# Layer 0's batches and heads written out without loops, and the experts' rows scattered by choice and token during the blocks

## The chip, the cores and the metric

The kernel runs on one core of a Trainium2 chip. The metric is device time in microseconds, the median of several executions of the same program.

## The reference

Two adaLN layers work on x of 4 batches x 1024 tokens x 256 features, in float32. Each sublayer has the form x = x + gate * f(layernorm(x) * (1 + scale) + shift), with gate, scale and shift from a small matrix product per batch.

Layer 0's f is first an attention with 16 heads of 16 features, whose keys are in effect convolved over three neighbouring positions and across heads before the softmax, and then a feed-forward part with squared ReLU and a count of spikes. Layer 1's f is first a causal linear attention, and then a mixture of eight experts, of which each token takes two:

```python
logits = xf @ Wg
top_w, top_i = jax.lax.top_k(logits, TOP_K)          # TOP_K = 2
top_w = jax.nn.softmax(top_w, axis=-1)
one_hot = jax.nn.one_hot(top_i, E, dtype=xf.dtype)
combine = jnp.einsum('nk,nke->ne', top_w, one_hot)
h = jnp.einsum('nc,ech->enh', xf, W1)
g = jnp.einsum('nc,ech->enh', xf, W2)
y = jnp.einsum('enh,ehc->enc', jax.nn.silu(h) * g, W3)
out = jnp.einsum('enc,ne->nc', y, combine)
```

## The kernel before

The order of the work is written by hand, one program per engine, joined by semaphores. In the names, an index (k, s, b, h) is that of the block, the buffer, the batch or the head. TensorE's inputs are split into a high half (`_hi`, rounded, made by ScalarE) and a low half (`_lo`, the rest, made by VectorE or GpSimd), and three products of halves make one of float32.

**Layer 0.** Each engine but SyncE walks over the four batches in a hardware loop (`pe.Fori(0, B)` L1165, `act.Fori` L1481, `dve.Fori` L2045, `pool.Fori` L679). A batch has 16 heads, a head 8 tiles of 128 queries. Heads 0 and 1 are written out, then a second loop, `Fori(0, 2) as part`, runs twice over a body of six heads (L1173, L1505, L2070), and the last two heads are written out again. GpSimd has a loop of its own over pairs of heads (L684). For each head ahead GpSimd adds two taps of the keys' convolution (`convolve_keys`, L634, its arithmetic at L644 and L646), makes the keys' low half (`split_keys`, L652, its arithmetic at L656) and splits V into three bf16 parts (`split_v`, L659, last step L668). Per tile TensorE computes scores (`score_tile`, L844), VectorE takes the maximum (L1627, L1629), ScalarE the exponential (L1260) and the high half of the probabilities (L1264), VectorE their low half (`probs_lo`, L1638), SyncE transposes both by DMA (`transpose_probs`, L479), TensorE multiplies with V (`times_v`, L859, L860) and VectorE sums the parts (`sums`, L1645). In a batch's last two heads VectorE also computes the layer norm of the next batch (`next_norm`, L1655), TensorE transposes it, and `project_qkv(b + 1, range(4))` projects its keys (L1178, L821). This is done behind the last batch as well, with batch 0's data again, because the loop's body is one. Beside the transposes SyncE stores a tile of zeros for each of the first 288 tiles (L481): they clear the DRAM scratch of routed rows.

**The middle.** Eight groups of 512 tokens go through layer 0's output projection and feed-forward part and layer 1's attention. For each batch, `choose` (L1832) finds the two largest logits of every token, and `find_places` (L1866) their weights (into `weight_all`) and the row of each in a DRAM scratch where every expert has a region. GpSimd then scatters the tokens' normed rows (`H3`) with 16 indirect DMAs (L708). `block_table` (L1909) lists for 39 blocks of 256 rows which expert and which rows they take. It also turns the tokens' places into positions in the blocks' output (`place_u`, L1944 to L1955).

**The expert blocks.** SyncE fetches for each block W1 and W2 (L519), the rows (L527) and W3 (L533), and stores the result of four blocks before (`store_block`, L537). ScalarE makes the high halves. GpSimd makes the low halves of W3 (L723) and of W1 and W2 (L717), in the order of `block_split`. TensorE transposes the rows (L1104), and computes hidden columns in four parts (`block_features`, L1093 to L1095) two parts ahead of the output (`block_output`). Between them stand ScalarE's SiLU (L1429), VectorE's gating (`hidden`, L1968), ScalarE's high half, and VectorE's low half (L1973). VectorE copies the finished rows out of PSUM (`keep_rows`, L1980).

**The end.** When all rows are stored, GpSimd gathers them back for each of the 32 tiles of tokens, two indirect DMAs a tile (L749) into a ring of eight, ScalarE weighs the first (`weigh_first`, L1468), VectorE the second and adds (L2012), multiplies with the gate (L2015) and adds to the residual (`combine`, L2017). SyncE stores the output by 512 tokens (L590). The residual had been loaded at the start of the blocks (L574).

Of the kernel before, what the change touches and what calls it, by code (L numbers as in the profile page):

```python
# [16 lines left out]
P = 128  # L17
# [26 lines left out]
def adaln_two_layer_kernel(nc, query, Wq0, bq0, Wk0, bk0, Wv0, bv0, Wo0, bo0, conv_w, conv_b, W_fc, W_proj, c0, wmod0,  # L44
# [11 lines left out]
    G = 2  # L56
# [22 lines left out]
    BLANKS = ROWS // P  # L79
    assert ROWS % P == 0 and BLANKS <= B * H0 * S // P  # L80

    mod_rows_dram = nc.dram_tensor("mod_rows_scratch", (2, B, NMOD), F32, kind="Internal").ap()
    routed_dram = nc.dram_tensor("routed_rows_scratch", (ROWS, E), F32, kind="Internal").ap()
    expert_dram = nc.dram_tensor("expert_rows_scratch", (NBK * BLK, E), F32, kind="Internal").ap()
# [3 lines left out]
    with ExitStack() as ctx:  # L88
# [63 lines left out]
        weight_all = sb("weight_all", [P, B, TOP * T])  # L152
# [9 lines left out]
        arena = sb("arena", [P, 64 * KB])  # L162
# [14 lines left out]
        MODA = MOD[:, :, :, :].rearrange("p l m e -> p (l m) e")[:, 0:2 * (B + 1), :].rearrange(  # L177
# [44 lines left out]
        XB = [at(k, TG, E, space=arena) for k in (56, 60, 0, 4)]  # L222
        EM = at(8, C, 4, P, space=arena)
        NB = at(12, TG, E, space=arena)
        H3 = [at(16 + 4 * i, TG, E, space=arena) for i in range(4)]
        hT3 = at(32, C, GT, space=arena)
        MODV = [MOD[:, :, :, :], at(36, 2 * 6, E, space=arena).rearrange("p (l m) e -> p l m e", l=2)]
        AL = [at(48 + 4 * i, TG, E, space=arena) for i in range(2)]
# [11 lines left out]
        blank = KV[0][:, :, :].rearrange("p c n -> p (c n)")  # L240

# [3 lines left out]
        xrow = [at(24 + 2 * s, 2, E) for s in range(2)]  # L245
        yrow = [at(28 + 2 * s, 2, E) for s in range(2)]
        silu = [at(32 + i, BLK) for i in range(2)]
# [9 lines left out]
        blocks_of = at(34, NX, NX)  # L257
        nblk = at(34.5, NX)
        upto = at(34.75, NX)
        past = at(35, NBK, NX)  # L260
        past_rows = at(36.5, NBK, NX)
        table_f = at(38, 2, NBK)
        table = at(38.5, 2, NBK).bitcast(I32)
        place_u = at(39, B * TOP * T).bitcast(U32)
        past1 = at(40, NBK)
        first1 = at(40.25, NBK)
        spots2 = at(40.5, B * TOP * T)
        shift = at(41, NX - 1, B * TOP * T)

        RING = 8  # L270
        Yg = at(0, RING * TOP, E)
        weighed = [at(16 + i, E) for i in range(2)]
# [130 lines left out]
        s_ys = [sem(f"s_ys{s}") for s in range(2)]  # L403
        s_yg = [sem(f"s_yg{i}") for i in range(RING)]
        s_half = sem("s_half")
# [38 lines left out]
        def _(sp):  # L444
# [28 lines left out]
            def transpose_probs(t):  # L473
# [6 lines left out]
                if t < BLANKS:  # L480
                    sp.dma_start(routed_dram[t * P:(t + 1) * P, :], blank).then_inc(s_blank, 16)  # L481

            def attention_batch(b):

                sp.wait_ge(s_hT0_ps, (b + 1) * G * C)
                for g in range(G):
                    load_batch((b + 1) % B, g)
# [1625 lines left out]
```

## Time and profile before

| | |
|---|---|
| runs, median (lowest to highest) | 3231.16 us (3230.64 to 3233.43), 3 runs |
| the profiled execution's own time | 3231.75 us |
| its span, first to last instruction | 3230.0 us |
| mean granted TensorE clock | 0.946 |
| TensorE matmul, weight load | busy 88%, 68% of the span |
| VectorE, ScalarE, GpSimd | busy 70%, 62%, 62% |
| instructions | 59927 |
| time by engine in the chain that ended last | GpSimd's queue 34%, GpSimd 15%, TensorE 26%, "issue" 14%, VectorE 5%, ScalarE 3% |

All times below are of one profiled execution and counted from its first instruction. The profile names TensorE PE (its weight loads PEld), VectorE DVE, ScalarE ACT, GpSimd POOL and SyncE SP; L844 is line 844 of the kernel. A row gives the start, the duration, the engine, line and operation, output and inputs, and in brackets how long the engine had been idle and what ended that. "issue" as a releaser means that the engine waited for nothing that the profile shows. A line that belongs to a helper (L1190, ScalarE's copy) stands for many uses, so the tile's name has to be read with it. A row of windows gives the busy time of TensorE, its weight load, VectorE, ScalarE and GpSimd with the number of instructions, then the granted clock, the mean busy share of the DMA engines and what they moved.

### The profile page before, as it was taken

To read this page: it belongs to the slowest core of one execution; us is meant where nothing else is said; L and a number is where in the kernel's file an instruction comes from. 1 tells how busy PE (TensorE), PEld (TensorE's weight loads), DVE (VectorE), ACT (ScalarE), POOL (GpSimd) and SP (SyncE) were. 2 spreads that over 40 slices of the span, in tenths; PEclk is the share of its full clock that TensorE was granted. 3 is DMA by queue.
4 is the path that set the end of the run, shared out by engine and by line. 5 is a ranking of instruction groups with operands and counts; after the bars stand their busy time and mean duration, and the time that the engine had idled before them with its cause. 6 is when DMAs were issued, how large, how long until landed. Compare 5 with 4: busy or idle time off the path is not lost.

```text
span 3230.0 us, 59927 instructions
## 1 busy us (share of the span) xinstructions
PE 2849.3 (88%) x20536; PEld 2208.8 (68%) x20536; DVE 2273.9 (70%) x4088; ACT 1995.9 (62%) x2645; POOL 1997.1 (62%) x1363
## 2 busy tenths in 40 slices
PE   7999998999998999998999996888898985599980
PEld 4777776777776777776777774555566664599980
DVE  4787887787886887886887883677766675355544
ACT  4787875787875887875887862444342332466651
POOL 2998991998982998973998960111221203677766
PEclk9999999999999999999999998999998997799995
DMA  4999996999996998985898984001010001777754
GB/s 148 181 197 185 199 197 130 189 199 182 197 195 126 197 169 147 158 153 112 157 157 149 158 148 122 7 20 40 32 54 1 33 7 43 251 232 230 232 159 148
DMA packets 1214545, 455.47 MB, mean 141 GB/s; under 512 B 1077024, under 2 KB 1187384, under 8 KB 1214272
## 3 DMA queue, kind: packets, MB, share of 16 engines
q1 hardware_dynamic: 1207136, 434.02, 64.7%
q0 software_dynamic: 7136, 17.90, 1.7%
q8 instruction: 161, 2.64, 0.3%
q14 instruction: 112, 0.92, 0.1%
HBM read 114.37 MB, written 68.99 MB: 57 GB/s over the span
## 4 chain that ended last, share of the span: by engine, by line
POOLq 34%; PE 26%; POOL 15%; issue 14%; DVE 5%; ACT 3%; DMA 1%; DVEq 1%; SPq 1%; ACTq 0%
POOLq L650 18%; POOLq L645 11%; POOL split L656 6%; POOL work L644 5%; PE pv_bank L940 3%; POOLq L663 3%; PE score_c L952 3%; PE pv_bank L997 2%; PE score_c L1014 2%; PE pv_bank L1093 1%; POOL work L749 1%; PE score_b L1093 1%; PE score_b L1094 1%; PE score_b L1095 1%; PE pv_bank L1095 1%
## 5 line engine op out<-in xcount | busy, mean ns | idle before, releaser
L844 PE MATMUL score_a<-split 128*128 128x512 f32 x2064 | 524.8, 404 | 36.8 <-issue 13.5
L844 PE MATMUL score_b<-split 128*128 128x512 f32 x2064 | 514.5, 398 | 18.8 <-POOL split L656 11.5
L844 PE MATMUL score_c<-split 128*128 128x512 f32 x2016 | 508.0, 401 | 24.1 <-POOL split L656 20.1
L644 POOL TENSOR_SCALAR work<-work,filt_h 128x1024 f32<-128x1024 f32 x180 | 512.9, 2849 | 10.2 <-issue 10.2
L844 PEld LDWEIGHTS score_a<-split 128*128 128x128 f32 x2064 | 380.7, 191 | 116.9 <-issue 37.4
L698 POOL TENSOR_TENSOR work<-work,bqkvu_row 128x1024 f32<-128x1024 f32 x32 | 77.6, 2424 | 600.9 <-ACT work L1190 600.9
L844 PEld LDWEIGHTS score_b<-split 128*128 128x128 f32 x2064 | 374.7, 188 | 94.1 <-issue 13.5
L844 PEld LDWEIGHTS score_c<-split 128*128 128x128 f32 x2016 | 369.6, 190 | 98.2 <-issue 17.3
L859 PEld LDWEIGHTS pv_bank<-V_head,arena 128*128 128x128 f16 x4096 | 227.7, 96 | 134.3 <-issue 131.4
L646 POOL TENSOR_TENSOR hT<-hT,work 128x1024 f32<-128x1024 f32 x128 | 306.4, 2394 | 14.1 <-issue 0.2
L859 PE MATMUL pv_bank<-V_head,arena 128*128 128x49 bf16 x4096 | 281.8, 186 | 2.0 <-DMA arena<-work 1.9
L646 POOL TENSOR_TENSOR Hn<-Hn,work 128x1024 f32<-128x1024 f32 x112 | 268.3, 2396 | 12.4
L1627 DVE TENSOR_REDUCE neg_max<-score_a 128x1 f32<-128x1024 f32 x172 | 210.5, 1224 | 91.7 <-PE score_a L844 91.2
L1260 ACT ACTIVATE score_a<-score_a,exp_bias 128x1024 f32<-128x1024 f32 x172 | 187.0, 1087 | 141.4 <-DVE exp_bias L1629 137.1
L860 PE MATMUL pv_bank<-V_head,arena 128*128 128x33 bf16 x4096 | 271.8, 178 | 0.0
L1627 DVE TENSOR_REDUCE neg_max<-score_c 128x1 f32<-128x1024 f32 x168 | 205.7, 1224 | 86.8 <-PE score_c L844 85.7
L1627 DVE TENSOR_REDUCE neg_max<-score_b 128x1 f32<-128x1024 f32 x172 | 210.4, 1223 | 75.5 <-PE score_b L844 74.4
L1260 ACT ACTIVATE score_c<-score_c,exp_bias 128x1024 f32<-128x1024 f32 x168 | 182.7, 1088 | 108.1 <-DVE exp_bias L1629 103.6
L1260 ACT ACTIVATE score_b<-score_b,exp_bias 128x1024 f32<-128x1024 f32 x172 | 187.0, 1087 | 98.9 <-DVE exp_bias L1629 94.3
L860 PEld LDWEIGHTS pv_bank<-V_head,arena 128*128 128x128 f16 x4096 | 232.0, 96 | 1.5 <-issue 1.3
L1638 DVE SCALAR_TENSOR_TENSOR work<-score_b,work 128x1024 f16<-128x1024 f32 x172 | 208.6, 1213 | 18.8 <-issue 18.5
L632 POOL TENSOR_TENSOR pool_tick<-ident 128x1 f32<-128x1 f32 x245 | 48.1, 196 | 275.4 <-DVE work L2063 247.4
(307 smaller groups left out, 6641.0 us busy)
## 6 DMA issues: line engine op xcount, KB each, us to landing
work<-in_L_ffn_W_dram SPq DMA_DIRECT2D x117, 512.0 KB, 4.6
routed_rows_scratch<-KV SPq DMA_DIRECT2D x288, 128.0 KB, 2.8
work<-routed_rows_scratch SPq DMA_DIRECT2D x39, 256.0 KB, 4.1
expert_rows_scratch<-work SPq DMA_DIRECT2D x39, 256.0 KB, 4.1
arena<-work SPq DMA_TRANSPOSE x512, 4.4
X<-in_L_attn_query_dram SPq DMA_DIRECT2D x10, 512.0 KB, 6.7
heads_scratch<-work SPq DMA_DIRECT2D x4, 1024.0 KB, 5.4
arena<-heads_scratch SPq DMA_DIRECT2D x8, 512.0 KB, 3.8
```

The lines of the kernel that those rows point to most:

```text
L644: nc.gpsimd.tensor_scalar(tap, K_raw[:, c, t:t + S], filt_h[i][:, c, t:t + 1], None, ALU.mult)
L645: nc.gpsimd.drain()
L646: last = nc.gpsimd.tensor_tensor(Kt[i][:, c, :], Kt[i][:, c, :], tap_mid if t == 1 and c == 0 else tap, ALU.add)
L650: nc.gpsimd.drain()
L656: nc.gpsimd.tensor_tensor(Kt_lo[i][:, c, :], Kt[i][:, c, :], Kt_hi[i][:, c, :].bitcast(F32), ALU.subtract).then_inc(s_kt_lo, 1)
L663: nc.gpsimd.drain()
L844: last = mm(scores[lt % 3][:, ks], w[:, c, q], k[i][:, c, ks], start=(c == 0 and w is Q_hi and k is Kt_hi), stop=(c == C - 1 and w is Q_lo))
L859: mm(pv, PT_hi[r][:, kt, :], V_head[i][:, kt, :], start=(kt == 0), stop=False)
L860: last = mm(pv[:, 0:VW - D0], PT_lo[r][:, kt, :], V_head[i][:, kt, 0:VW - D0], start=False, stop=(kt == T - 1))
L1260: nc.scalar.activation(ps, ps, ACT.Exp, bias=exp_bias[:, qt % 2:qt % 2 + 1]).then_inc(s_exp, 1)
L1627: V_.tensor_reduce(neg_max[:, i:i + 1], scores[lt % 3][:, :], AX, ALU.max, negate=True)
L1638: V_.scalar_tensor_tensor(out=P_lo[r], in0=scores[lt % 3][:, :], scalar=PSCALE, in1=P_hi[r], op0=ALU.mult, op1=ALU.subtract).then_inc(s_p_ ...
```

## The change

Layer 0: the loops over batches and over `part` of TensorE, ScalarE and VectorE become ordinary Python loops, so that all of their instructions stand in the program one behind another. GpSimd's loops stay. With constants for the batch, the last batch leaves out the norm, the transposes and the key projection of a next one.

Experts: each routed row grows from 256 to 260 floats. The four behind it are the token's number, the first weight, the second less the first, and the number of the expert chosen first (from which a block tells whether it serves a row as first or second choice). `row_targets` on VectorE works out, for the 256 rows of a block, the target row (choice * 4096 + token) and the weight. `keep_rows` multiplies with the weight as it copies out of PSUM. GpSimd scatters the rows with two indirect DMAs a block into a scratch of results. At the end SyncE loads both choices of 512 tokens at a time, in order and with plain DMAs, and VectorE adds, gates and adds to the residual. W3's low half moves from GpSimd to VectorE, and the computation of `place_u`, the gathers and `weigh_first` go. The blank rows come from a tile of their own, 260 wide.

```diff
@@ layer 0, TensorE (ScalarE and VectorE alike; GpSimd's loops are not touched)
-            with pe.Fori(0, B) as b:
+            for b in range(B):
                 project_qkv(b, range(4, 12))
...
-                with pe.Fori(0, 2) as part:
+                for part in range(2):
                     for k in range(SPAN):
                         attention_head(b, part * SPAN + (2 + k), 2 + k)
                 for h in range(H0 - 2, H0):
                     attention_head(b, h, h)
-                project_qkv(b + 1, range(4))
+                if b < B - 1:
+                    project_qkv(b + 1, range(4))
@@ VectorE, attention_head
-                next_stats, last_head = hs == H0 - 2, hs == H0 - 1
+                next_stats, last_head = hs == H0 - 2 and b < B - 1, hs == H0 - 1
...
-                    if last_head:
+                    if last_head and b < B - 1:
                         next_norm(b, qt)
@@ SyncE, blank rows
-                    sp.dma_start(routed_dram[t * P:(t + 1) * P, :], blank).then_inc(s_blank, 16)
+                    sp.dma_start(routed_dram[t * P:(t + 1) * P, :], blank[:, t % 2, :]).then_inc(s_blank, 16)
@@ SyncE, block_rows
                 if wait:
                     sp.wait_ge(s_xt, k - 1)
+                    sp.wait_ge(s_meta, k - 1)
@@ SyncE, the end (store_block is gone)
+            sp.wait_ge(s_added, 32 * NBK)
+            for n in range(NG):
+                for k, rows in enumerate((Y1, Y2)):
+                    first = k * B * S + n * GT
+                    sp.dma_start(rows[n // G][:, n % G * TG:(n % G + 1) * TG, :],
+                                 results_dram[first:first + GT, :].rearrange("(t p) e -> p t e", p=P)
+                                 ).then_inc(s_results[n], 16)
@@ GpSimd, blocks
+            def send_rows(k, s, after):
+                if after:
+                    pool.wait_ge(s_w12_lo, 2 * k + 6)
+                    pool.wait_ge(s_added, 32 * k)
+                pool.wait_ge(s_yo, k + 1)
+                tick(2)
+                for t in range(2):
+                    nc.gpsimd.indirect_dma_start(results_dram[:, :], bass.IndirectOffsetOnAxis(to_row[:, s, t:t + 1], 0),
+                                                 yrow[s][:, t, :], None).then_inc(s_added, 16)
+
+            def block_split(k, s, send, after):
+                if send:
+                    send_rows(k - 1, 1 - s, after)
+                for i in range(2):
+                    weights_lo(k + 2, s, i)
...
+            for k in range(NBK - 3, NBK):
+                nc.gpsimd.drain()
+                pool.wait_ge(s_added, 32 * k)
+                send_rows(k, k % 2, False)
@@ VectorE, choose and find_places
+                for g in range(G):
+                    meta, tiles = routed[(b * G + g) % 4], slice(g * TG, (g + 1) * TG)
+                    V_.tensor_scalar(meta[:, :, E + 3:E + 4], top[:, 4, tiles].unsqueeze(2), -1.0, float(NX), ALU.mult, ALU.add)
+                    V_.tensor_scalar(meta[:, :, E:E + 1], own_row[:, tiles].unsqueeze(2), float(b * S), None, ALU.add)
...
+                for g in range(G):
+                    meta, tiles = routed[(b * G + g) % 4], slice(g * TG, (g + 1) * TG)
+                    first_w = weights[:, tiles].unsqueeze(2)
+                    V_.tensor_scalar(meta[:, :, E + 1:E + 2], first_w, 1.0, None, ALU.mult)
+                    V_.tensor_tensor(meta[:, :, E + 2:E + 3], weights[:, T + g * TG:T + (g + 1) * TG].unsqueeze(2),
+                                     first_w, ALU.subtract)
@@ VectorE, blocks
+            def row_targets(k, s, added):
+                if added:
+                    dve.wait_ge(s_added, 32 * k - 32)
+                row = [xrow[s][:, :, E + i:E + i + 1].rearrange("p t i -> p (t i)") for i in range(4)]
+                for t in range(2):
+                    V_.tensor_scalar(second[:, t:t + 1], row[3][:, t:t + 1], table_f[:, 0, bass.ds(k, 1)], None,
+                                     ALU.not_equal)
+                V_.drain()
+                for t in range(2):
+                    V_.tensor_scalar(to_row[:, s, t:t + 1], second[:, t:t + 1], float(B * S), row[0][:, t:t + 1],
+                                     ALU.mult, ALU.add)
+                    last = V_.tensor_scalar(to_weight[:, s, t:t + 1], second[:, t:t + 1], row[2][:, t:t + 1],
+                                            row[1][:, t:t + 1], ALU.mult, ALU.add)
+                last.then_inc(s_meta, 1)
+                V_.drain()
...
+            def keep_rows(k, s, reused):
                 dve.wait_ge(s_o, HC * k + HC)
+                if reused:
+                    dve.wait_ge(s_added, 32 * k - 32)
+                for t in range(2):
+                    last = V_.tensor_scalar(yrow[s][:, t, :], bank[2 + s][:, t * E:(t + 1) * E],
+                                            to_weight[:, s, t:t + 1], None, ALU.mult)
+                last.then_inc(s_yo, 1)
 
+            def expert_block(k, s, old, ahead):
                 hidden(k, 2, (lambda: rows_lo(k + 1, 1 - s)) if ahead else None)
                 if old > 0:
+                    keep_rows(k - 1, 1 - s, old >= 3)
                 hidden(k, 3)
                 if ahead:
+                    out_weights_lo(k + 1, 1 - s)
                     for i in range(2):
                         hidden(k + 1, i)
+                    row_targets(k + 1, 1 - s, old > 0)
@@ VectorE, combine: for n in range(NG), 512 tokens each
+                y1, y2, x = Y1[n // G][:, half, :], Y2[n // G][:, half, :], XF[n // G][:, half, :]
+                dve.wait_ge(s_results[n], 32)
+                V_.tensor_tensor(y1, y1, y2, ALU.add)
+                V_.drain()
+                V_.tensor_tensor(y1, y1, gb_rows[:, n // G:n // G + 1, :].to_broadcast([P, TG, E]), ALU.mult)
+                V_.drain()
+                V_.tensor_tensor(x, x, y1, ALU.add).then_inc(s_fin, 1)
```

## Rows read from the trace of the kernel before

**Rows 1.** Windows (us; busy of PE, PEld, DVE, ACT, POOL; clock, DMA, GB/s), blocks
```profile
2771.00:3138.00 367.00, 358.35 (x2964) 357.19 (x2964) 179.51 (x389) 238.68 (x468) 277.95 (x117) 0.98 0.71 230
```
**Rows 2.** order of time, VectorE, the last copy and the last addition
```profile
3138.14 0.69 DVE L1980 COPY work<-pv_bank 128x512 f32<-128x512 f32 x1 [1.07 <-PE pv_bank L1095]
3225.17 0.43 DVE L2017 TENSOR_TENSOR X<-X,work 128x256 f32<-128x256 f32 x1
```
**Rows 3.** the instructions of line L749: min/median/max ns, first and last start
```profile
L749 POOL DMA_INDIRECT work<-expert_rows_scratch,work x64: 943/949/1175, 3141.2 to 3220.9; - x64
```
**Rows 4.** order of time, GpSimd, the last step of three heads in batch 0
```profile
292.63 0.43 POOL L668 TENSOR_TENSOR V_head<-kv_new,V_head 128x128 bf16<-128x128 f32 x1
324.29 0.43 POOL L668 TENSOR_TENSOR V_head<-kv_new,V_head 128x128 bf16<-128x128 f32 x1
350.95 0.42 POOL L668 TENSOR_TENSOR V_head<-kv_new,V_head 128x128 bf16<-128x128 f32 x1
```
**Rows 5.** chain of waits (start, us), first and last of four pieces
```profile
313.09 4.00 issue
...
1737.28 5.18 issue
```
**Rows 6.** order of time, TensorE and VectorE, between batches 0 and 1
```profile
532.58 5.37 PE L821 MATMUL score_b<-hT,WqT 128*128 128x512 f32 x8 [3.23 <-issue]
543.28 2.36 DVE L2053 TENSOR_TENSOR split<-work,split 128x1024 fp32r<-128x1024 f32 x2 [3.53 <-ACT split L1190]
```
**Rows 7.** order of time, TensorE and VectorE, the last head of batch 3
```profile
1908.88 2.99 PE L844 MATMUL score_a<-split 128*128 128x512 f32 x12 [0.51 <-POOL split L656]
1912.13 2.97 PE L844 MATMUL score_b<-split 128*128 128x512 f32 x12
1943.66 1.22 DVE L1638 SCALAR_TENSOR_TENSOR work<-score_b,work 128x1024 f16<-128x1024 f32 x1
1955.78 0.26 DVE L1645 TENSOR_REDUCE work<-pv_bank 128x32 f32<-128x96 f32 x1 [8.16 <-PE pv_bank L860]
```
**Rows 8.** order of time, a small operation of layer 0 and one block's turn
```profile
313.59 0.27 DVE L1629 TENSOR_SCALAR exp_bias<-neg_max,convb_row 128x1 f32<-128x1 f32 x1
2808.54 0.68 DVE L1980 COPY work<-pv_bank 128x512 f32<-128x512 f32 x1
2812.91 4.77 POOL L717 TENSOR_TENSOR split<-work,split 128x1024 fp32r<-128x1024 f32 x2
2816.03 0.43 DVE L1968 TENSOR_TENSOR score_b<-score_b,work 128x256 f32<-128x256 f32 x1 [0.51 <-ACT work L1429]
2817.61 0.68 DVE L1980 COPY work<-pv_bank 128x512 f32<-128x512 f32 x1
2818.72 0.28 PE L1093 MATMUL score_a<-split 128*128 128x256 f32 x1
```
**Rows 9.** the DMA issues: count (KB each), median us to landing
```profile
arena<-work SPq DMA_TRANSPOSE x512, 4.4
routed_rows_scratch<-arena,place POOLq DMA_INDIRECT x64, 2.4
work<-expert_rows_scratch,work POOLq DMA_INDIRECT x64, 2.8
```
**Rows 10.** order of time, ScalarE in the tail, the weighing of the sixth tile
```profile
3159.01 0.51 ACT L1468 ACTIVATE work<-work,weight_all 128x256 f32<-128x256 f32 x1 [3.13 <-DMA work<-expert_rows_scratch,work]
```
**Rows 11.** order of time, SyncE's queue, the third of four residual loads
```profile
2774.76 2.95 SPq L574 DMA_DIRECT2D work<-residual_scratch  x1
```
**Rows 12.** order of time, VectorE in the middle, beside GpSimd's addition at 2402.00
```profile
2401.94 0.69 DVE L1703 TENSOR_TENSOR hT<-score_a,bo_row 128x512 f32<-128x512 f32 x1
2402.72 2.17 DVE L1707 TENSOR_TENSOR hT<-hT,arena 128x512 f32<-128x512 f32 x1
```
**Rows 13.** busy time in a head with blank stores and in one without
```profile
366.50:393.40 26.90, 26.18 (x226) 20.79 (x225) 22.24 (x33) 21.88 (x22) 24.81 (x18) 1.00 1.04 197
1636.50:1663.20 26.70, 26.22 (x226) 20.69 (x225) 21.90 (x33) 21.68 (x23) 24.88 (x17) 1.00 0.92 157
```

More of the change, by code:

```diff
@@ L151, in adaln_two_layer_kernel @@
         place_all = sb("place_all", [P, B, TOP * T])
-        weight_all = sb("weight_all", [P, B, TOP * T])
+        weights = sb("weights", [P, TOP * T])
+        blank = sb("blank", [P, 2, RW])
+        own_row = sb("own_row", [P, T])
+        to_row = sb("to_row", [P, 2, 2], U32)
+        to_weight = sb("to_weight", [P, 2, 2])
+        second = sb("second", [P, 2])
         region = sb("region", [P, NX])
@@ L402, in adaln_two_layer_kernel @@
         s_yo = sem("s_yo")
-        s_ys = [sem(f"s_ys{s}") for s in range(2)]
-        s_yg = [sem(f"s_yg{i}") for i in range(RING)]
-        s_half = sem("s_half")
+        s_meta = sem("s_meta")
+        s_added = sem("s_added")
+        s_results = [sem(f"s_results{i}") for i in range(B * G)]
         s_fin = sem("s_fin")
@@ L556, in _ @@
                 attention_batch(b)
-            sp.wait_ge(s_h0, 2 * (B + 1))
             load_mod(0)
@@ L606, in _ @@
             nc.gpsimd.memset(tiny[:, :], TINY)
+            nc.gpsimd.iota(own_row[:, :], pattern=[[P, T]], base=0, channel_multiplier=1,
+                           allow_small_or_imprecise_dtypes=True)
+            nc.gpsimd.drain()
+            for k in range(2):
+                nc.gpsimd.tensor_scalar(blank[:, k, E:E + 1], own_row[:, k:k + 1], float(TOP * B * S), None, ALU.add)
+            nc.gpsimd.drain()
             nc.gpsimd.memset(eps_ln[:, :], 1e-5).then_inc(s_ident, 1)
@@ L1480, in _ @@
                 first_features(0, g)
-            with act.Fori(0, B) as b:
+            for b in range(B):
                 for u in range(8):
@@ L1504, in _ @@
                     attention_head(b, h, h)
-                with act.Fori(0, 2) as part:
+                for part in range(2):
                     for k in range(SPAN):
@@ L1512, in _ @@
             experts()
-            for n in range(B * T):
-                weigh_first(n)
         @block.vector
@@ L2043, in _ @@
             V_.memset(mod_tmp[:, 0, 0, 0:1], 0.0).then_inc(s_modrow, 1)
-            with dve.Fori(0, B) as b:
+            for b in range(B):
                 for i in range(C):
@@ L2069, in _ @@
                     attention_head(b, h, h)
-                with dve.Fori(0, 2) as part:
+                for part in range(2):
                     for k in range(SPAN):
@@ L2080, in _ @@
             dve.wait_ge(s_fin_in, 16 * (2 * B))
-            for n in range(B * T):
+            for n in range(NG):
                 combine(n)
```

179 lines of the change are left out of this document (61 added, 118 removed).

## Prediction, made before the changed kernel was run

> **What bounds the kernel now.** I cut the span into stages first. In the expert blocks, 2771 to 3138 us, TensorE is busy 358.35 of 367 us [rows 1]. The 92 us behind them begin with the last block's copy (3138.14) and end behind VectorE's last addition (3225.17) [rows 2]. Between the two GpSimd issues 64 gathers, from 3141.2 to 3220.9, one per 1.26 us at 0.95 us each [rows 3]. So a block costs what TensorE costs, and the tail what GpSimd issues; the reader should see that the first and last gather span nearly all of it.
>
> In layer 0 I looked for the period of a head on GpSimd, by the last cast of V: 26.66 us (324.29 to 350.95), but 31.66 us from 292.63 to 324.29 [rows 4]. GpSimd works through such a head with hardly a pause, so it sets the pace, except at that one head. The chain of waits shows why: at that place it has a piece in which its engine waited for nothing that the profile shows ("issue"). There is one per batch, four in all, 4.00 us the first and 5.18 the last [rows 5], each where the loop over `part` turns back; two are like the first and two like the last. I read it as the price of a backward jump in a long body. A second one, 3.23 us on TensorE, stands where the batch loop turns back [rows 6].
>
> **The change, part by part.**
>
> Part loop written out: the excess of the turning head over the pace is 4.7 us in batch 0 (31.66 less about 26.9, since the next pair is 26.66 and 26.9), 0.7 more than its 4.00 in the chain. With 0.7 on each of the four it is 2 x (4.00 + 5.18) + 2.8 = **21.2 us** [rows 4, 5]. GpSimd keeps its own loops; they turn inside the 26.7 us pace and stay.
>
> Batch loop written out: TensorE's 3.23 us precedes the Q projection; ScalarE's Q copies follow, and VectorE, which waits 3.53 us for them until 543.28 [rows 6], then gives V, for which GpSimd waits. VectorE's own slack is larger than 3.23, so all of it counts: three turns, **9.7 us**.
>
> End of batch 3: the next batch's norm, transposes and projections go. The last head's scores start at 1908.88 and 3.25 us apart [rows 7]; with the norm between VectorE's steps its last low half starts at 1943.66. Eight tiles at 3.25 end at 1934.8, and 4.5 us for maximum, exponential and copy put it at 1939.3 (today 4.7 at the last tile). Then 1.2 us for itself, 4.4 for the transposing DMA [rows 9] and 0.5 for the product with V lead to 1945.4, where the trace has the sums at 1955.78, 8.16 us of idle before them (TensorE projects a batch that doesn't exist) [rows 7]. **10.4 us**.
>
> Routing: for each batch eight small VectorE operations write weight, row and choice beside the row. A small one takes 0.27 us alone, and some 0.1 in a row [rows 8]; with one more drain that is 0.8 us, wholly on the path in batch 3 (its scatters wait for it) and half on it in the other three, **+2.0 us**. The 16 scatters of a batch stay; rows of 1040 for 1024 bytes add 0 to 0.3.
>
> Blocks: GpSimd loses the low half of W3 (2.4 us, half of 4.77 for two [rows 8]) and gains two scatters, 2 x 0.95 + 0.3 + a tick of 0.2 = 2.4 us. VectorE gains that low half (128x1024, 2.36 for two, so 1.2 us [rows 6]), two scaled copies for one copy of 0.68 (+0.1), and the targets: two small operations, a drain, four more, a drain, 1.0 us. The block is 9.07 us (2808.54 to the like copy at 2817.61), so VectorE goes from 4.8 to 7.1 us of it [rows 8]. Its order delays the next hidden product by 0.5 us; TensorE works some 4.3 us on other columns between a hidden product and its use, of which the chain through ScalarE and VectorE takes 2.3, so 2 us of slack cover it. The next block's first product (2818.72) needs the low halves of W1 and W2, which GpSimd ends at 2817.68 [rows 8]; it will start them about 0.1 later, so this is covered by 0.9.
>
> New waits: VectorE's targets for block k+1 wait until the scatters of block k-1 have landed, and behind them in VectorE's order stands the hidden product of k+1 that TensorE needs. The scaled copy of k-1 ends 2809.6; GpSimd's tick and two scatters end 2812.3; the targets are due at 2815.5 (the next hidden product stands at 2816.03 [rows 8], less their 1.0 and plus the 0.5 already spent). So a landing within about 3.1 us of the second scatter's end costs nothing; beyond that every block grows by the difference. The rows bound it: 2.4 and 2.8 us from issue are medians, 1.45 and 1.85 behind the 0.95 of the issue [rows 3, 9]. One pair of gathers met a 512 KB store, and its reader started at 3159.01 [rows 10]; the second of that pair, the twelfth gather, had ended at 3156.1 by the spacing of [rows 3], so it took 2.9. In a block each pair meets W1 and W2 (1 MB). I take 2.9, hence nothing; the upper end is 3.9. SyncE's wait for the targets of k-2 passes a full block late and costs nothing; the row fetch, the W3 fetch and the W1/W2 fetch keep their places (VectorE frees W3 earlier than GpSimd did). In the first block the targets come before anything covers them: **+1.5 us**.
>
> Tail: the last copy starts at 3138.14 [rows 2] and takes 0.8. The two scatters before it land at about 3140, then 0.3 + 2.2 + 1.85, so the loads are issued from 3144.4. SyncE's 1 MB loads follow one another by 2.95 us [rows 11]; the first pair of 512 KB lands at 3149. Each of eight groups needs three 128x1024 operations on VectorE: 0.69 for 512 elements [rows 12] and 1.2 for 1024 [rows 6], plus 0.08 for the drain, so 3.8 a group and 30.3 in all, until 3179.3. The loads and stores, 12 MB at 2.95 us each, need 35.4 us from 3145 and end at the same time. From the last addition to the end is 3230.0 - 3225.6 = 4.4 us, so 3184.4: **45.6 us** less. It is 43 if stores and loads hinder each other, 48 if a pair lands sooner.
>
> Sum on the profiled execution, 3231.75 us: -21.2 - 9.7 - 10.4 + 2.0 + 1.5 - 45.6 = -83.4, so 3148.4. The median of the runs is 0.6 lower, and I predict **3148 us**.
>
> A rule speaks against the move of W3's low half. The rows first: VectorE's 128x512 operation with both inputs in SBUF takes 2.17 us while GpSimd's addition runs beside it, and 0.69 with one input in PSUM just before [rows 12]. So the one on VectorE stood until GpSimd's was through. In the block, the low half falls due at 2811.3, when GpSimd issues scatters, and its W1 starts at 2812.8: no overlap, cost nothing. The Trainium skill (SBUF — State Buffer, Who interferes with whom) has it that a VectorE instruction with two SBUF inputs and a GpSimd one that reads SBUF exclude each other for a whole instruction; by this rule, the trace agrees.
>
> **The rivals.**
>
> A: the landing paces the blocks. If it takes 3.6 us, each of 37 blocks grows by 0.53, some 20 us, of which the slack swallows 1.5: 3166. For it speaks the gather of 2.9 beside half the load, against it that the fetches leave gaps. The Trainium skill (DMA: Bandwidth & Descriptors, Queues, rings and completion order) says that an engine turns between rings packet by packet, so a scatter would wait for one packet and not for the whole megabyte; that favours my forecast.
>
> B: the exclusion strikes after all, because scatters and low half drift apart. Then VectorE stands up to 2.4 us before the low half, 0.4 to 1.0 more than the slack: 38 times 1.0, 3186. Against it: the low half follows the scaled copy by 1.7 us, GpSimd's next reading by 2.7.
>
> C: writing out does not remove the pauses, since instructions still have to be fetched. 31 us less gain: 3179. Against it: bodies of six heads run now without any such pause inside.
>
> D, slower: the wider blank rows fill the DMA engines in layer 0. With blanks a head has a DMA share of 1.04, without 0.92, at the same period [rows 13]: 0.12 x 26.9 = 3.2 us a head, in 36 heads. It decides once the share that the engines can really carry is passed; the wider rows must add 2.3 us a head to cancel 83. If a 1040-byte row went as two pieces at double price it would be up to 3.2 x 36 = 115, so 3263. Against it: from 0.92 to 1.04 the period did not move, and 16 bytes are 1.6%. The Trainium skill (DMA: Bandwidth & Descriptors, How a descriptor splits into AXI transactions) lets rows off a 256-byte boundary take more beats; I estimate from its scheme up to a quarter more, 0.8 us a head, under the point.
>
> **How the numbers follow.** Forecast 0.60 (its own range 3141 to 3158: +-3 tail, +-4 loops, 0 to 4 blocks), A 0.20, B 0.05, C 0.07, D 0.04, the rest in between or below. Holding A whole and the near part of the others gives 3140 to 3174. 0.2% (about 6 us) is what a measurement of this kernel can tell from no change; only D ends beyond it on the slow side, and an extreme A: faster 0.94, same 0.01, slower 0.05.
>
> **What would show it.** Right: no "issue" wait over 1 us in layer 0, heads at 26.7 us throughout; the heads' load behind layer 0 some 41 us earlier; blocks at 9.07 us; from the last product to the end 46 us with VectorE's additions back to back. Wrong: a VectorE wait for the results scratch before the small target operations (A), a W3 low half of 2 us or more (B), pauses in the middle of each batch (C), heads of 29 us up to the middle of batch 2 (D).

## The result, and the profile after

The changed kernel takes **3181.41 us** (median of 4 runs, 3174.82 to 3182.10), the kernel before, beside it, 3230.9: ratio 0.9838 [0.9826, 0.9851], 49.5 us less. I had forecast 3148 and a range up to 3174. It is faster, but by little more than half of what I had said. The profiled run took 3174.82 us (span 3173.1) and is the fastest of the four; it is set against the 3231.75 (span 3230.0) of before.

I cut the two spans at the same events: the store of the last heads, the first transposes of the blocks, the last copy of a block's output, the end. The order of time gives the cuts of after; the first row is SyncE's store of the heads, the third VectorE's last scaled copy:

```profile
1903.68 0.39 SPq L494 DMA_DIRECT2D heads_scratch<-work  x1
...
2716.24 1.12 PE L1109 MATMUL score_c<-ident,work 128*128 128x128 f32 x4 [31.50 <-DMA work<-routed_rows_scratch]
...
3127.63 0.88 DVE L1995 TENSOR_SCALAR work<-pv_bank,to_weight 128x256 f32<-128x256 f32 x2 [1.74 <-PE pv_bank L1100]
```

In the kernel before the same cuts are 1957.00, 2771.00 and 3138.14 (the last is in [rows 2]; the windows of [rows 1] begin at the second). So:

| stage | before | after | difference | predicted |
|---|---|---|---|---|
| layer 0, to the store of the heads | 1957.0 | 1903.7 | -53.3 | -41.3 |
| middle, to the first transposes of the blocks | 814.0 | 812.6 | -1.4 | +2.0 |
| blocks, to the last copy | 367.1 | 411.4 | **+44.3** | +1.5 |
| tail | 91.9 | 45.5 | -46.4 | -45.6 |
| span | 3230.0 | 3173.1 | -56.9 | -83.4 |

**Blocks.** The windows view, in the columns of [rows 1]: TensorE has 370 us of work in 412, where it had 358 in 367.

```profile
2716.00:3127.60 411.60, 370.11 (x2964) 361.92 (x2964) 259.46 (x700) 240.02 (x468) 278.99 (x192) 0.97 0.63 206
```

What VectorE waited for from 2760 to 3060 (total us, times, longest), and then the one wait that the view lists for TensorE in the same stretch:

```profile
DVE split L1965 <- ACT split L1196: 50.3, 88, 0.8
DVE second L1973 <- DMA expert_results_scratch<-work,to_row: 39.5, 30, 2.0
```

```profile
PE score_a L1098 <- DVE split L1953: 24.0, 26, 1.7
```

L1973 is the first small operation of `row_targets`. It waited in 30 of 30 blocks, 1.3 us in the mean, for the scatters of the block two before the one whose targets it works out. TensorE loses its time behind that wait: VectorE's low half of the next block's rows (L1953) stands in VectorE's order after the targets. The kernel before has no such wait. One block in order of time, the engines mixed:

```profile
2907.75 0.90 SPq L522 DMA_DIRECT2D work<-in_L_ffn_W_dram  x2
2909.36 1.47 POOL L735 DMA_INDIRECT expert_results_scratch<-work,to_row  x1 [0.30 <-issue]
2914.77 0.34 DVE L1973 TENSOR_SCALAR second<-work 128x1 f32<-128x1 f32 x2 [1.99 <-DMA expert_results_scratch<-work,to_row]
2916.49 0.43 DVE L1960 TENSOR_TENSOR score_b<-score_b,work 128x256 f32<-128x256 f32 x1 [0.59 <-issue]
2917.64 0.38 PE L1098 MATMUL score_a<-split 128*128 128x256 f32 x1 [1.69 <-DVE split L1953]
2917.79 0.86 DVE L1995 TENSOR_SCALAR work<-pv_bank,to_weight 128x256 f32<-128x256 f32 x2
2918.80 0.19 POOL L639 TENSOR_TENSOR pool_tick<-ident 128x1 f32<-128x1 f32 x1 [3.16 <-DVE work L1995]
2919.45 0.98 POOL L735 DMA_INDIRECT expert_results_scratch<-work,to_row  x1 [0.46 <-issue]
2920.74 1.10 POOL L735 DMA_INDIRECT expert_results_scratch<-work,to_row  x1 [0.30 <-issue]
```

Read it as a ring, a chain in which each step waits for the one before and the last starts the first again. The second scatter ends at 2910.83, and VectorE passes its wait for the landing at 2914.77 (3.94 us). Then come the targets, the hidden product that stands behind them, the scaled copy (ends 2918.65), GpSimd's tick (a small operation ahead of each pair) and two scatters. At 2921.84 the next pair is on its way: 3.94 + 7.07 = 11.01 us. W1 and W2 (SyncE's L522) were issued 0.3 us ahead of the pair. The part without the landing is 6.64 and 7.06 us, alternating from block to block, 6.85 in the mean. From the second scatter of block 0 to that of block 35 it is

```profile
2747.45 1.74 POOL L735 DMA_INDIRECT expert_results_scratch<-work,to_row  x1 [0.30 <-issue]
...
3102.41 1.07 POOL L735 DMA_INDIRECT expert_results_scratch<-work,to_row  x1 [0.30 <-issue]
```

(3103.48 - 2749.19) / 35 = 10.12 us a block, so the landing takes 3.3 us in the mean. A block takes 1.05 us more than the 9.07 of before, 37 us over 35 blocks. Behind block 35 stands a second thing, nowhere in the prediction:

```profile
3103.51 4.77 POOL L724 TENSOR_TENSOR split<-work,split 128x1024 fp32r<-128x1024 f32 x2
3117.02 0.19 POOL L639 TENSOR_TENSOR pool_tick<-ident 128x1 f32<-128x1 f32 x1 [8.73 <-issue]
3121.39 0.34 DVE L1973 TENSOR_SCALAR second<-work 128x1 f32<-128x1 f32 x2 [7.43 <-DMA expert_results_scratch<-work,to_row]
```

GpSimd stood 8.73 us at the drain ahead of the first of the last three pairs, and VectorE 7.43 behind it. The 37 us and these 7.4 make up the 44.3; what else differs (0.8 us more up to the first copy, 1.2 less and 0.5 more among the last ones) cancels.

**Tail.** From the last copy to the end, 45.5 us. The last scatters wait for the landing of the pair before them (1.73 us, GpSimd's tick at 3129.46), the loads go at 3133.81, VectorE's first addition stands at 3139.34:

```profile
3129.46 0.19 POOL L639 TENSOR_TENSOR pool_tick<-ident 128x1 f32<-128x1 f32 x1 [1.73 <-DMA expert_results_scratch<-work,to_row]
3133.81 0.37 SPq L584 DMA_DIRECT2D work<-expert_results_scratch  x1
...
3139.34 1.23 DVE L2031 TENSOR_TENSOR work<-work,arena 128x1024 f32<-128x1024 f32 x1 [10.84 <-DMA arena<-expert_results_scratch]
3143.09 1.22 DVE L2031 TENSOR_TENSOR work<-work,arena 128x1024 f32<-128x1024 f32 x1
...
3168.48 1.23 DVE L2035 TENSOR_TENSOR X<-X,work 128x1024 f32<-128x1024 f32 x1
```

VectorE then works with one pause of 0.46 us, one group of 512 tokens per 3.75 us.

**Layer 0.** No engine but GpSimd waits over 0.43 us for nothing that the profile shows (TensorE had seven such pauses, 3.06 to 3.45 us), and the turns to the next batch are as in these rows, TensorE's Q projections of batch 1:

```profile
520.15 3.68 PE L826 MATMUL score_b<-hT,WqT 128*128 128x512 f32 x8
523.66 3.60 PE L826 MATMUL score_c<-hT,WqT 128*128 128x512 f32 x8
```

The first of them took 5.37 us in the kernel before, behind its pause of 3.23 [rows 6].

### The profile page after: what moved, and what is told of

It is laid out like the page before. It is cut to its first block, busy times and chain, and to the rows that moved or that the text cites. A ratio compares the mean times of both kernels' runs of the same rounds, so it can differ in the third digit from the quotient of the medians.

```text
span 3173.1 us, 57121 instructions
## 1 busy us (share of the span) xinstructions
PE 2828.0 (89%) x20504; PEld 2195.7 (69%) x20504; DVE 2325.6 (73%) x4314; ACT 1977.3 (62%) x2607; POOL 1938.6 (61%) x1380
## 4 chain that ended last, share of the span: by engine, by line
POOLq 36%; POOL 16%; issue 16%; PE 16%; DVE 6%; DMA 4%; ACT 3%; DVEq 1%; SPq 1%; ACTq 0%
POOLq L657 18%; POOLq L652 11%; POOL work L651 5%; POOL split L663 5%; POOLq L670 4%; PE pv_bank L945 4%; DMA expert_results_scratch<-work,to_row 3%; PE score_c L957 3%; PE pv_bank L1002 2%; POOL split L724 2%; PE score_c L1019 2%; POOL pool_tick L639 1%; POOL expert_results_scratch L735 1%; POOLq L672 1%; PE score_a L905 1%
## 5 line engine op out<-in xcount | busy, mean ns | idle before, releaser
L639 POOL TENSOR_TENSOR pool_tick<-ident 128x1 f32<-128x1 f32 x284 | 54.9, 193 | 350.8 <-DVE work L2081 228.1
L1634 DVE SCALAR_TENSOR_TENSOR work<-score_a,work 128x1024 f16<-128x1024 f32 x172 | 208.1, 1210 | 1.4 <-ACT work L1270 1.2
```

The costliest lines, as they stand in the source:

```text
L1634: V_.scalar_tensor_tensor(out=P_lo[r], in0=scores[lt % 3][:, :], scalar=PSCALE, in1=P_hi[r], op0=ALU.mult, op1=ALU.subtract).then_inc(s_p_ ...
```

## The experiments

Twelve more kernels were timed, each beside the kernel before. "4S" is the changed kernel with four slots of targets (the first experiment below).

| kernel | median, us | ratio to before |
|---|---|---|
| changed kernel | 3181.4 | 0.9838 [0.9826, 0.9851] |
| 4S | 3138.1 | 0.9713 [0.9697, 0.9729] |
| changed, loads behind the landing | 3138.9 | 0.9716 [0.9699, 0.9732] |
| changed, no drain | 3171.3 | 0.9816 [0.9800, 0.9833] |
| before, layer 0 written out | 3177.3 | 0.9837 [0.9817, 0.9857] |
| before, part loop written out | 3206.5 | 0.9930 [0.9913, 0.9947] |
| changed, layer 0 as before | 3225.8 | 0.9986 [0.9975, 0.9997] |
| 4S, no drain | 3131.3 | 0.9694 [0.9678, 0.9710] |
| 4S, drain in every block | 3132.4 | 0.9692 [0.9676, 0.9708] |
| 4S, one drain behind the loop | 3143.9 | 0.9727 [0.9711, 0.9743] |
| 4S, two drains | 3137.3 | 0.9714 [0.9695, 0.9732] |
| 4S, no drain, GpSimd's loops written out | **3122.3** | 0.9662 [0.9646, 0.9678] |
| the same, loads behind the landing | 3124.0 | 0.9664 [0.9648, 0.9680] |

### Four slots of targets

```diff
-        to_row = sb("to_row", [P, 2, 2], U32)
-        to_weight = sb("to_weight", [P, 2, 2])
+        to_row = sb("to_row", [P, 4, 2], U32)
+        to_weight = sb("to_weight", [P, 4, 2])
...
-                    dve.wait_ge(s_added, 32 * k - 32)
+                    dve.wait_ge(s_added, 32 * k - 96)
...
-                with dve.Fori(2, (NBK - 3) // 2) as pair:
-                    for s in range(2):
-                        expert_block(pair * 2 + s, s, 3, True)
+                with dve.Fori(1, (NBK - 3) // 4) as four:
+                    for m in range(4):
+                        expert_block(four * 4 + m, m % 2, m, 3, True)
```

> The targets and weights of a block get four slots in place of two, so VectorE writes those of block k+1 once the scatters of block k-3 have landed, not those of k-1. Nothing else changes. My theory (the landing of the scatters, beside W1 and W2, sets the block): VectorE's wait for the results scratch ahead of the small target operations is gone, a block falls from 10.2 to 9.1 to 9.3 us, the kernel from 3181 to about 3142 us (3138 to 3150), while the landing itself stays at some 3.3 us behind the second scatter. Rival (the block has grown through work: VectorE's low half and targets, or GpSimd's scatters, late low halves of W1 and W2): the wait only moves to another instruction, a block stays above 9.9 us and the kernel within 5 us of 3181.

3138.1 us, 43.3 less. The wait is gone from VectorE's list from 2760 to 3060, and GpSimd's ticks stand 9.07 us apart:

```profile
3046.81 0.19 POOL L639 TENSOR_TENSOR pool_tick<-ident 128x1 f32<-128x1 f32 x1 [1.07 <-DVE work L1997]
3055.88 0.19 POOL L639 TENSOR_TENSOR pool_tick<-ident 128x1 f32<-128x1 f32 x1 [1.08 <-DVE work L1997]
```

The scatters are no quicker. DMA issues from 2760 to 3060 of the changed kernel and then of this one (count, median us from issue to landing):

```profile
expert_results_scratch<-work,to_row POOLq DMA_INDIRECT x58, 4.6
```

```profile
expert_results_scratch<-work,to_row POOLq DMA_INDIRECT x66, 4.7
```

So VectorE does all that it was given (259 us of work in the blocks of either kernel) at the old pace. It was the ring, not the work: rival A of the prediction holds. The edit has a side effect: the block loops of VectorE and GpSimd now turn after four blocks and no longer after two. The next experiment leaves those loops as they were and gains as much, so the fewer turns are not what gives the 43 us.

### The loads of W1 and W2 behind the landing

```diff
                 if wait:
                     sp.wait_ge(s_w12_lo, 2 * k - 2)
+                if landed:
+                    sp.wait_ge(s_added, 32 * k - 96)
```

> SyncE issues W1 and W2 of block k only after the scatters of block k-4 have landed; the two slots of targets stay. It moves the 1 MB load from beside the pair of scatters to behind it, some 3 us later. My theory (the landing grows through that load): the landing behind the second scatter falls from 3.3 to about 1.6 us, VectorE's wait for the results scratch goes, a block takes 9.1 to 9.4 us, unless the load now comes too late for ScalarE's high halves; kernel 3143 to 3155 us. Rival (the landing is long because 256-token scatters into scattered rows are long by themselves, or because of the x and W3 loads): the landing stays near 3.3 us and the kernel at 3175 to 3190.

3138.9 us, with the two slots kept. The median to landing falls, in the same stretch:

```profile
expert_results_scratch<-work,to_row POOLq DMA_INDIRECT x66, 3.1
```

VectorE's wait at L1975 shrinks to 0.9 us in all over 33 blocks, and from the second scatter of block 0 to that of block 35 a block takes (3066.93 - 2749.34) / 35 = 9.07 us. The 8.73 us at the drain stay. So the landing is long because a megabyte is under way beside it, and the ring opens at a landing below some 2.2 us behind the second scatter. The Trainium skill (DMA: Bandwidth & Descriptors, Queues, rings and completion order) has engines turn between rings packet by packet, which I had used in favour of a short landing; the runs show 3.3 us beside the load and 1.45 alone (scatter end 3119.94, targets 3121.39), so the turning does not keep the load's weight away.

### The drain

```diff
             for k in range(NBK - 3, NBK):
-                nc.gpsimd.drain()
+                pool.wait_ge(s_w12_lo, 2 * NBK)
                 pool.wait_ge(s_added, 32 * k)
```

> Ahead of the last three pairs of scatters GpSimd's drain is replaced by a wait on its own count of low halves (and each of the three ticks writes its own element). Theory D (the drain behind W1 and W2's low halves costs the 8.7 us that GpSimd stood before the scatters of block 36): the stall is gone, kernel 7 to 8 us shorter than the changed kernel, 3173. Theory F (GpSimd fetches instructions there, having just left its loop): the stall of 8 to 9 us stays at the same scatters, kernel at 3181 +-3.

3171.3 us, 10.1 less, and GpSimd has no such pause there (tick of block 36):

```profile
3109.86 0.19 POOL L639 TENSOR_TENSOR pool_tick<-ident 128x1 f32<-128x1 f32 x1 [0.49 <-DVE work L1995]
```

Together with the four slots:

> Four slots of targets and no drain ahead of the last three pairs. In the four-slot kernel the drain still stood 8.73 us; behind it the last copy waited 2.46 us and the last scatters began 3.7 us behind the last copy. If both go, 3132 us (3130 to 3134), 6 us under the four-slot kernel. If the stall is a fetch of instructions after all, it comes back elsewhere and the kernel stays at 3138.

3131.3 us, as expected, 6.8 less than with four slots and the drain. Three more kernels start from this one and ask what such a drain costs. First one ahead of every pair of scatters of blocks 1 to 35:

```diff
                 if after:
+                    nc.gpsimd.drain()
                     pool.wait_ge(s_w12_lo, 2 * k + 6)
```

> The kernel with four slots and no drain (3131 us), with a drain put ahead of every pair of scatters of blocks 1 to 35. Theory D1 (a drain behind GpSimd's two low halves and a pair of scatters always costs the 8.7 us): a block grows from 9.07 to some 17 us on GpSimd, the kernel to 3380 us or more. Theory D2 (a drain is cheap there, as those of layer 0 are, and the 8.7 us belong to the first one behind the loop): below 0.5 us per block, hidden behind the wait for the scaled copy, 3131 to 3135 us.

3132.4 us, as D2 has it, but the drain that shows is the first one of the blocks and not one behind the loop:

```profile
2757.39 0.26 POOL L639 TENSOR_TENSOR pool_tick<-ident 128x1 f32<-128x1 f32 x1 [3.04 <-issue]
```

Then a single one between the loop and the scatters of block 35:

```diff
+            nc.gpsimd.drain()
             block_split(NBK - 3, 0, 0, True, True)
```

> The kernel with four slots and no drain (3131 us), with one drain directly behind GpSimd's block loop, ahead of the scatters of block 35 (the low halves of W1 and W2 stand just before it in the loop's last turn). D1 or a price of the first drain behind the loop: 8.7 us of standing there, of which the order of the blocks takes back about half, 3133 to 3138. If the 8.7 us need the program's end (the code behind the last low halves is what is fetched late): nothing, 3131.

3143.9 us, 12.6 more than without a drain and above the range I gave. The low halves for the last block stand behind it and start at 3076.26, where the kernel without a drain has them at 3067.46. GpSimd stands 8.59 us, so the pause does not need the end of the program:

```profile
3073.33 0.19 POOL L639 TENSOR_TENSOR pool_tick<-ident 128x1 f32<-128x1 f32 x1 [8.59 <-issue]
```

Last the same, with a second drain after GpSimd's turn of block 19:

```diff
-            with pool.Fori(1, (NBK - 3) // 4) as four:
+            with pool.Fori(1, 5) as four:
...
+            nc.gpsimd.drain()
+            with pool.Fori(5, (NBK - 3) // 4) as four:
```

> The kernel with four slots and one drain behind GpSimd's block loop (3144 us), with a second drain halfway through the blocks, after block 19. Seen so far: 8.6 to 8.7 us for the first drain after the 16 scatters of the last batch and those of all blocks (86 to 88), 3.0 us after 18, some 1 us after 2. Theory N (a drain takes about 1 us and 0.09 more for each scatter since the last one): some 6 us (5 to 7) halfway, after 54 to 56, and 3.5 to 4.5 behind the loop, after 32; kernel 3135 to 3143. Theory O (the first drain after a long stretch without one costs 8.6 us, whatever lies between): 8.6 us halfway, and 8.6 or nothing behind the loop.

3137.3 us (one of its four runs 3146.1). The two pauses:

```profile
2924.76 0.19 POOL L639 TENSOR_TENSOR pool_tick<-ident 128x1 f32<-128x1 f32 x1 [6.20 <-issue]
...
3072.26 0.61 POOL L639 TENSOR_TENSOR pool_tick<-ident 128x1 f32<-128x1 f32 x1 [2.88 <-issue]
```

Theory O falls. What orders the pauses is the number of scatters since the last drain, and for that the scatters of the middle have to be counted right. The last drain ahead of the blocks stands behind GpSimd's additions for the eighth group of 512 tokens, and the scatters of batches 2 and 3 both come after it, 16 each. These are the changed kernel's rows, the last addition and the first scatter of each batch:

```profile
2614.23 2.34 POOL L705 TENSOR_TENSOR work<-work,bqkvu_row 128x1024 f32<-128x1024 f32 x1 [1.07 <-ACT work L1196]
2627.75 0.98 POOL L715 DMA_INDIRECT routed_rows_scratch<-arena,place  x1 [11.18 <-DVE place L1893]
...
2686.89 0.96 POOL L715 DMA_INDIRECT routed_rows_scratch<-arena,place  x1 [38.95 <-DVE place L1893]
```

So 32 precede the blocks, and not the 16 that the expectation counts:

| where | scatters since the last drain | pause, us |
|---|---|---|
| two drains, the second | 32 | 2.88 |
| drain in every block, the first | 34 | 3.04 |
| two drains, the first | 70 | 6.20 |
| one drain behind the loop | 102 | 8.59 |
| changed kernel, and 4S | 104 | 8.73 |

All five lie within 0.2 us of one line, 0.08 us for each scatter and 0.3 on top (the tick behind the 2.88 took 0.4 us longer than others). N's slope was right, its 1 us on top too high. The time since the last drain does not order them: the pause is 8.73 us in the changed kernel and in 4S, some 490 and 450 us behind it. What GpSimd does in that pause no trace says.

### The two halves apart

`before` with layer 0's loops written out and without the fifth batch's work (the same edits as in the change), and with the part loop alone:

```diff
-                with pe.Fori(0, 2) as part:
+                for part in range(2):
                     for k in range(SPAN):
                         attention_head(b, part * SPAN + (2 + k), 2 + k)
```

> The kernel before with layer 0's part and batch loops written out on TensorE, ScalarE and VectorE and with the work for a fifth batch gone; experts, routing and tail as before. If the two halves of the change add up as I read them from the traces: layer 0 and the middle give 53 to 56 us, so 3175 to 3178 us, with the heads' load 53 us earlier and blocks of 9.07 us. By the terms of the prediction it would be 41 us: 3190. If part of the 53 us comes from the blank rows or the routing (the experts' half), it comes out at 3182 or more.

> The kernel before with nothing but the loop over `part` written out on TensorE, ScalarE and VectorE; the batch loops stay, and the fifth batch's work too. The prediction's term for it is 21.2 us: 3210. If the gain of layer 0 beyond the prediction (53 us for 41) comes through these loops (first heads of a batch that were late as well), it gives 24 to 30 us: 3202 to 3207. If it lies at the turns of the batch loop (15.8 us measured at GpSimd's boundaries for 9.7), it is 21 +-2.

3177.3 and 3206.5 us: 54 less for all of layer 0, 23.2 for the part loop, so some 30 for batch loop and end. In the profiled runs their stores of the heads stand at 1903.51 and 1931.16, so the changed kernel's 1903.68 owes nothing to the experts' half. The kernel with the part loop alone still turns its batch loop, and shows at once where the prediction had fallen short (TensorE where the batch loop turns, then the windows of the two products, clock in the third column from the end):

```profile
524.71 5.18 PE L821 MATMUL score_b<-hT,WqT 128*128 128x512 f32 x8 [3.25 <-issue]
529.73 3.60 PE L821 MATMUL score_c<-hT,WqT 128*128 128x512 f32 x8
```

```profile
524.70:529.70 5.00, 4.99 (x8) 2.26 (x9) 4.05 (x9) 0.69 (x1) 0.00 (x0) 0.69 1.02 302
529.70:533.20 3.50, 3.50 (x10) 1.56 (x9) 2.47 (x2) 1.37 (x2) 0.00 (x0) 1.00 0.23 72
```

Behind the pause the granted clock is 0.69 in the mean over 5 us, part of them at 1.2 GHz and the rest at 2.4, and the product takes 1.5 us more. The clock alone accounts for it: 3.60 / 0.69 = 5.2. In the changed kernel both products run at 1.00.

The changed kernel with these edits taken back (layer 0's loops, and its work for a fifth batch, as in the kernel before):

> The changed kernel with layer 0's loops and its fifth batch's work as before: the experts' half of the change alone. My theory (the halves are independent; the blocks give back, with 37 landings and the 8.7 us before the scatters of block 36, what the tail saves): within 5 us of the kernel before, 3229 to 3236. By the terms of the prediction it would be 42 us faster, 3189; rival (layer 0 written out is what made the blocks slow, through longer programs): 3190 to 3200.

3225.8 us (ten runs, 3220.1 to 3234.3), 3.9 less than before: at the edge of what can be told from nothing, and a little under what I expected. The experts' half alone gives back nearly all that its tail saves. The sum of the halves, 54 + 3.9 = 58, is 8 more than the 49.5 of both. The traces place most of that outside the experts: in the profiled run the store of the heads stands at 1951.92, 5.1 us earlier than in the kernel before, where the two have the same loops. Why, I did not find out. From that store to the end it takes 1272.7 us, the kernel before 1273.0. That the straight programs of layer 0 slow the blocks is ruled out by the blocks themselves. With layer 0's loops as before, a block takes (3155.35 - 2796.32) / 35 = 10.26 us, no less than the 10.12 of the changed kernel, and with layer 0 written out ahead of the old experts it takes 9.07.

### GpSimd's own loops

```diff
-            with pool.Fori(0, B) as b:
+            for b in range(B):
...
-                with pool.Fori(0, H0 // 2 - 1) as pair:
+                for pair in range(H0 // 2 - 1):
```

> The kernel with four slots and no drain, and besides it GpSimd's own two loops of layer 0 written out. The low half of the keys starts 0.58 us behind GpSimd's last piece of work where its short loop turns and 0.28 us where it doesn't, so a turn costs 0.3 us, 28 turns 8 us at the most: 3124 to 3132 us. If any backward jump costs like those of the long bodies (4 us and more), GpSimd's turns would have shown it already, and if a straight program is fetched too slowly for its engine, this kernel is slower than 3132.

3122.3 us, 9.0 less, **the fastest version**, 3.4% under the kernel before. Where the loop turned, GpSimd's pause ahead of the low half of the keys falls from 0.58 to 0.16 us (the changed kernel's row, then this one's):

```profile
364.01 2.41 POOL L663 TENSOR_TENSOR split<-hT,split 128x1024 fp32r<-128x1024 f32 x1 [0.58 <-issue]
```

```profile
363.86 2.40 POOL L663 TENSOR_TENSOR split<-hT,split 128x1024 fp32r<-128x1024 f32 x1 [0.16 <-issue]
```

The head behind a turn goes from 26.90 us (V's last step at 343.39 and 370.29) to 26.56 (343.82 and 370.38), the heads between stay at 26.66. So a turn of this short loop cost 0.3 us, where those of the long bodies cost over 3. Other short pauses of the body, up to 0.24 us ahead of a tick, shrank too, so the 0.3 need not be the turn alone.

The same with the loads behind the landing (the edit of the second experiment):

> The kernel with four slots, no drain and GpSimd's loops written out (3122 us), with W1 and W2 loaded only once the scatters of block k-4 have landed. With four slots nobody waits for the landing, so a shorter one is worth nothing: 3120 to 3124 us. If the load beside the scatters also slows GpSimd's second scatter (1.26 us for 0.98) and through it the low halves that TensorE waits for at a block's start, it gains 0.1 to 0.3 us a block: 3112 to 3119 us.

3124.0 us: nothing, or 1.6 us worse. With four slots nobody waits for the landing.

## Why the prediction was wrong

1. **Part loop, -21.2**: 23.2 measured alone. Right, also head by head: the four heads behind a turn take 31.66 to 32.89 us in the kernel before and 26.93 each without the loop, 21.4 in all.
2. **Batch loop, -9.7**: mis-sized. GpSimd's last step for V comes 18.9 us earlier in the kernel with all of layer 0 written out (1866.21) than in the one with the part loop alone (1885.13), 1.0 of it from the start: 6.0 us a turn for the 3.2 I took. I took the pause from its row and not the slow product behind it, though 5.37 us stood in [rows 6] beside the pause (3.68 in the changed kernel). Another 1 to 1.5 us a turn lie in how the last head before it and VectorE's 2.3 us pause at its own turn fall out; I did not separate these.
3. **End of batch 3, -10.4**: from GpSimd's last step to the store 46.03 us with the part loop alone and 37.30 without the fifth batch, -8.7. Nearly right. From the end of the last low half to its product with V it took 5.5 us, for the 4.4 that I had for the transposing DMA.
4. **Routing, +2.0**: the middle took 1.4 us less, and from the heads' load to the first transposes the changed kernel needs 0.3 more than the kernel with layer 0 alone (810.28 and 809.97). Small and over-estimated.
5. **Blocks, +1.5**: the step that failed, +44.3. I held that the landing of the scatters costs nothing, and it set the pace of every block. Both figures of that step were off. The threshold: I had "a landing within about 3.1 us of the second scatter's end costs nothing", from the place where VectorE's targets fall due in the old order. What decides is the sum round the ring. Without the landing that is 6.85 us, not the 5.9 that my figures add up to: from the copy's end to the scatters' end I had 2.7 us and it took 3.2; from the targets to the next copy's end I had 3.2 and it took 3.45 to 3.9, with the 0.17 or 0.59 us that VectorE stands before the product behind the targets. So the landing costs from 9.07 - 6.85 = 2.2 us on. The landing: I took 2.9 from a pair of gathers beside 512 KB; it is 3.3 beside 1 MB. The right numbers were inside my bounds, and rival A named the mechanism, but priced it at 0.53 us a block where 1.05 came. Even with 2.9 the true threshold would have given 0.7 a block, 25 us.
6. **The drain, not in the prediction**: 8.7 us of standing. Without it the changed kernel is 10.1 us shorter and the one with four slots 6.8. It stands in the change ahead of the last three pairs; I counted two scatters and a tick there, and took the drain as free.
7. **Tail, -45.6**: -46.4. Right in its parts to within a microsecond: the loads go 6.2 us behind the last copy (6.3 by my figures), the first addition starts 0.8 later than I had it, and from the last addition to the end it takes 3.4 us for 4.4.

The errors partly offset each other: layer 0 gave 12 us more than I had forecast, and hides as much of the 42.8 us that the blocks fell short.

Of the rivals, A came true in its mechanism, at twice its price. B did not: VectorE's low half of W3 takes 1.22 us in the blocks. C did not: no pause over 0.43 us is left on the engines written out. The Trainium skill (Runtime: NRT & Kernel Launch, Instruction fetch mechanics) says that a taken branch out of the fetched window forces a fetch of the target's page, and that kernels do better unrolled; by this rule, the traces agree as far as they go (3.1 to 3.5 us for the long bodies on TensorE, 0.3 for GpSimd's short one). D did not: heads with blank stores keep their period.

## What to carry to other kernels

A buffer whose reuse waits for a DMA to land closes a ring through every engine between: add up the whole ring and compare it with the pace, not the one wait with a gap in the old order, and where it is near, two more small slots (here 32 more bytes a partition) can be worth it: they gave 43 us. Price a landing beside the traffic that will really run next to it. When a pause on TensorE goes, look at the products behind it too: a pause of 3.2 us had cost some 1.5 us more in clock.

## What the runs showed of the hardware

- A drain on GpSimd costs more the more indirect DMAs it has issued since the last one: 2.9 us after 32, 3.0 after 34, 6.2 after 70, 8.6 after 102, 8.7 after 104. With a wait on GpSimd's own semaphore in its place the pause was gone.
- The landing of a pair of 128-row scatters behind the end of the second: 1.45 us alone, 3.3 in the mean beside a 1 MB load (2.3 to 4.1 where VectorE waited for it).
- Loop turns: 3.06 to 3.45 us on TensorE and up to 4.7 on VectorE in bodies of six heads and more, 0.3 us on GpSimd in its body of two.
